# Post-norm transformer layer on one core: the sixteen value matmuls of four heads in one piece, ahead of the slot's transposes

## The chip, the cores and the metric

The kernel runs on one core of a Trainium2 chip. The metric is device time in microseconds (us). The kernel before took 2736.14 us (median of three runs, 2735.24 to 2736.19). The engines named below are TensorE (PE; its weight loads are listed apart as PEld), VectorE (DVE), ScalarE (ACT), GpSimd (POOL) and SyncE (SP, which issues the DMAs).

## The reference

Eight sequences of 512 tokens, 512 channels, fp32:

```python
x = _layernorm(x + attention(x, w_qkv, w_o))     # 16 heads of 32 channels, causal softmax
x = _layernorm(x + feed_forward(x, gate, up, down))  # 4096 wide, 4-bit weights with scales per 32
# attention: probs = softmax(mask(q @ k.T / sqrt(32))); attn = probs @ v; out = attn @ w_o.T
# feed_forward: (gelu(x @ Wg.T) * (x @ Wu.T)) @ Wd.T
```

Only the product of probabilities and values is touched by the change.

## The kernel before

The attention half handles one sequence ("batch", b = 0 to 7) after the other, and each batch in 16 slots, one per head. A slot is software-pipelined: in slot s PE computes the scores of head s, DVE masks them and takes the row maximum (line 665), ACT does the exponentials one slot later (line 553), POOL divides by the row sums two slots later (line 733), PE transposes the probabilities three slots later (line 434), and four slots later they are multiplied with the values. The values are done for four heads together (a group), so only every fourth slot has them: slots 3, 7, 11 and 15 of a batch (slot 3 has the last group of the batch before).

Within a slot PE runs through four steps k = 0 to 3. A step issues, in this order: the scores of query tile k; a quarter of the slot's projection (q, k, v of this or the next batch, or the output projection of the batch before, in slots 6 to 9); in a slot with values the four matmuls of key tile k (one per head); and the transposes of key tile k. Key tile k holds 128 keys and the 512 - 128 k queries that see them, so the four steps' value matmuls have 512, 384, 256 and 128 columns. The four heads of a step write four separate sets of 32 rows of one PSUM bank (`tile_position=(0, HD * j)`): each uses a quarter of the array's columns, and the four run beside each other. All other matmuls use the full array.

The transposed probabilities go through two PSUM banks: even key tiles are copied to SBUF (pT) by DVE (line 674), odd ones by ACT (line 561; the profile shows ACT's copies at the helper's line 509). The semaphores `t_free[0]` and `t_free[1]` count these copies, `t_writable(use)` and `t_taken(use)` give the counts to wait for, and `pv_done` counts finished value steps (line 448), which the copies wait for (lines 560 and 673) before they overwrite pT. In the kernel before, step k of the values waits only for the copy of key tile k of the preceding slot (line 442).

Each engine executes its own queue in program order. ACT's order within slot s (lines 544 to 585) is: for each k the exponential of query tile k of head s - 1, and for odd k the copy of the transposed key tile k; behind step 1 of slots 6 to 9 it converts a quarter of the next batch's activations to the high half of a split (`x_part`, line 562). The first two quarters are loaded by SP at the end of slot 5 (lines 359 to 361), behind the write of the stacked keys of slot 3, the reads of the stacked queries and the load of the residual rows (y).

The feed-forward half (lines 778 to 1753) follows; its first pieces are already started by `follow` beside the last batch and beside the sixteen slots after it, which finish the last batch.

Of the kernel before, what the change touches and what calls it, by code (L numbers as in the profile page):

```python
# [96 lines left out]
def attention_phase(nc, bank, xT_dram, x_dram, wqkvT, woT, tri, ident_dram, x1_dram, x1T_dram, qk_dram, feed_forward):  # L97
# [183 lines left out]
    def batches(body):  # L281
# [8 lines left out]
        scores_masked=(s_masked, BATCH * HEADS * TT + CREDIT),  # L290
        projected=(proj_done, use_base(BATCH - 1, True, True) + uses_before(OUT_SLOT, True, True, False)),
        stacked=(qk_written, BATCH * KC * 16),
        values_done=(pv_done, BATCH * GROUPS * TT),
        values_free=(a_split, BATCH * GROUPS),
        outputs_free=(proj_free, use_base(BATCH, False, True) + TT + CREDIT),
        transposes_free=[(t_free[t % 2], t_taken(x1T_use(BATCH, t, False))) for t in (TT - 2, TT - 1)],
# [3 lines left out]
    with block as block:  # L300
# [94 lines left out]
        @block.tensor  # L395
        def _(pe):
            def project(use, parity, kind, n, c):

                if c == 0:
                    pe.wait_ge(proj_free, use + 1)  # L400
                if kind in "qk":
                    out, left, right = proj_bank[parity][:, :], (w_h, w_l), (x_h, x_l)
                    cols = slice(0, SEQ)
                    first = "qk".index(kind) * HID + n * P
                    rows = slice(first, first + P)
                elif kind == "out":
                    out, left, right = proj_bank[parity][:, :], (a_h, a_l), (wo_h, wo_l)
                    rows, cols = slice(n * P, (n + 1) * P), slice(0, HID)
                else:
                    out, left, right = proj_bank[parity][:, 0:HID // 2], (x_h, x_l), (w_h, w_l)  # L410
                    first = 2 * HID + (HID // 2 if kind == "v_second" else 0)
                    rows, cols = slice(n * P, (n + 1) * P), slice(first, first + HID // 2)
                passes = ((0, 0), (0, 1), (1, 0))
                for i, (l, r) in enumerate(passes):
                    last = pe.matmul(out, left[l][:, c, rows], right[r][:, c, cols],
                                     start=(c == 0 and i == 0), stop=(c == KC - 1 and i == 2))
                if c == KC - 1:
                    last.then_inc(proj_done, 1)

            def scores(b, s, k):  # L420

                use = (b * HEADS + s) * TT + k
                pe.wait_ge(s_masked, use + 1)
                g, st = s % 4, s // 4 % 2
                n = max(P * (k + 1), FULL_RATE)
                pe.matmul(s_bank[k % 2][:, 0:n], q_st[:, st, g, k * P:(k + 1) * P], k_st[:, st, g, 0:n],  # L426
                          start=True, stop=True).then_inc(s_done, 1)

            def transpose_probs(use, count, h, k):
                if k == 0:  # L430
                    pe.wait_ge(norm_done, count * TT + TT)
                pe.wait_ge(t_free[k % 2], t_writable(use))
                for i in range(k, TT):
                    last = pe.transpose(t_bank[k % 2][:, (i - k) * P:(i - k + 1) * P],  # L434
                                        probs[:, h % 4, PCOL[i] + k * P:PCOL[i] + (k + 1) * P], ident[:])
                last.then_inc(t_done, 1)

            def values(use, count, c, k):

                if k == 0 and count >= 2:  # L440
                    pe.wait_ge(a_split, count - 1)
                pe.wait_ge(t_free[k % 2], t_taken(use))
                n = SEQ - k * P
                for j in range(4):
                    last = pe.matmul(o_bank[c % 2][HD * j:HD * j + HD, k * P:SEQ], v_rows[:, k, 4 * c + j, :],  # L445
                                     pT[:, j, TCOL[k]:TCOL[k] + n], start=k == 0, stop=k == TT - 1,
                                     skip_group_check=True, tile_position=(0, HD * j))
                last.then_inc(pv_done, 1)

            def transpose_x1(use, t):  # L450

                pe.wait_ge(t_free[t % 2], t_writable(use))
                for c in range(KC):
                    first = c // 2 * 256 + c % 2
                    last = pe.transpose(t_bank[t % 2][:, c * P:(c + 1) * P], y[:, t, first:first + 255:2], ident[:])  # L455
                last.then_inc(t_done, 1)

            pe.wait_ge(x_split, KC)
            for use, (kind, c) in enumerate(FIRST):

                pe.wait_ge(w_split, {"q": 1, "k": 2, "v_first": 3}[kind])
                for j in range(KC):
                    project(use, use % 2, kind, c, j)
            pe.wait_ge(const_loaded, 32)

            def body(b, cur, prev, nxt):
                base, todo = use_base(b, cur, prev), projections(cur, prev, nxt)
                for s in range(SLOTS):
                    if cur and s % 4 == 0:
                        c = s // 4  # L470
                        pe.wait_ge(stack_loaded[c % 2], b * 256 + (c // 2 + 1) * 128)
                    if cur and s == 4:
                        pe.wait_ge(proj_free, base + 2)
                    if cur and s == 12:
                        pe.wait_ge(proj_free, base + uses_before(OUT_SLOT, cur, prev, nxt) + 2)
                    pieces = [(kind, n, use, c) for kind, n, use, _ in todo.get(s, []) for c in range(KC)]
                    t_head, v_head = head_in(b, s, LAG_T, cur, prev), head_in(b, s, LAG_PV, cur, prev)
                    for k in range(TT):
                        if cur:
                            scores(b, s, k)  # L480
                        for kind, n, use, c in pieces[k * len(pieces) // TT:(k + 1) * len(pieces) // TT]:
                            if b == 0 and c == 0 and s < OUT_SLOT:
                                pe.wait_ge(w_split, {"q": 4, "k": 5, "v_second": 6}[kind])
                            if b == 1 and s == OUT_SLOT and c == 0:
                                pe.wait_ge(w_split, len(PIECES))
                            if s == OUT_SLOT:

                                pe.wait_ge(a_split, b * GROUPS - (GROUPS - 1 - c))
                            if s == NEXT_SLOT:
                                pe.wait_ge(x_split, b * KC + (KC + 1 + c))  # L490
                            project(base + use, use % 2, kind, n, c)
                        if v_head and v_head[1] % 4 == 3:
                            values(t_use(b, s - 1, k, cur, prev), v_head[0] // 4, v_head[1] // 4, k)
                        if t_head:
                            transpose_probs(t_use(b, s, k, cur, prev), *t_head, k)
                    for t in x1T_tiles(s, cur):
                        if prev:
                            pe.wait_ge(x1_done, b * TT - (TT - 1 - t))
                            transpose_x1(x1T_use(b, t, cur), t)
                    follow(start, b, s)  # L500

            start, rest = follower["tensor"](pe)
            batches(body)
            rest()

        @block.scalar
        def _(act):
# [33 lines left out]
            def body(b, cur, prev, nxt):  # L541
                base, todo = use_base(b, cur, prev), projections(cur, prev, nxt)
                sent = b * 8 + 4
                for s in range(SLOTS):
                    e_head, t_head = head_in(b, s, LAG_EXP, cur, prev), head_in(b, s, LAG_T, cur, prev)
                    for k in range(TT):
# [8 lines left out]
                        if t_head and k % 2:  # L555
# [1 line left out]
                            n = SEQ - k * P  # L557
                            act.wait_ge(t_done, t_use(b, s, k, cur, prev) + 1)
                            if count >= 4:
                                act.wait_ge(pv_done, (count // 4 - 1) * TT + k + 1)  # L560
                            copy(pT[:, h % 4, TCOL[k]:TCOL[k] + n], t_bank[1][:, 0:n]).then_inc(t_free[1], 1)
                        if k == 1 and OUT_SLOT <= s < NEXT_SLOT and nxt:
                            if s == OUT_SLOT:
# [14 lines left out]
                    group = group_in(b, s, cur, prev)  # L578
                    if group:
                        count, c = group  # L580
                        act.wait_ge(pv_done, (count + 1) * TT)
                        if c == 0 and prev:

                            act.wait_ge(proj_done, base + uses_before(NEXT_SLOT, cur, prev, nxt))
                        copy(a_h[:, c, :], o_bank[c % 2][:, :]).then_inc(a_high, 1)
# [7 lines left out]
        def _(dve):  # L593
# [52 lines left out]
            def body(b, cur, prev, nxt):  # L646
                base, todo = use_base(b, cur, prev), projections(cur, prev, nxt)
                for s in range(SLOTS):
# [6 lines left out]
                    for k in range(TT):  # L655
# [12 lines left out]
                        if t_head and k % 2 == 0:  # L668
# [1 line left out]
                            n = SEQ - k * P  # L670
                            dve.wait_ge(t_done, t_use(b, s, k, cur, prev) + 1)
                            if count >= 4:
                                dve.wait_ge(pv_done, (count // 4 - 1) * TT + k + 1)
                            dve.tensor_copy(pT[:, h % 4, TCOL[k]:TCOL[k] + n], t_bank[0][:, 0:n]).then_inc(t_free[0], 1)
                        for kind, n, use, high in split_after(todo, s, k):
                            if kind == "out":
                                add_residual(b, base + use, use % 2, n)
                            else:

                                if kind == "v_second" and n == 0 and prev:  # L680
                                    dve.wait_ge(pv_done, b * (GROUPS * TT))
                                if kind == "v_first" and n == 0:
                                    dve.wait_ge(pv_done, (b * GROUPS + 2) * TT)
                                project_low(base + use, high_base(b) + high, use % 2, kind, n)
                        if s == NORM_SLOT and k == 1 and prev:

# [1124 lines left out]
```

## Time and profile before

| | us |
|---|---|
| median of the timed runs | 2736.14 |
| the profiled execution | 2737.44 |
| its span, first to last instruction | 2735.6 |
| mean granted TensorE clock in it | 0.989 of full speed |

| engine | busy us | share of the span | instructions |
|---|---|---|---|
| PE | 2662.8 | 97% | 13314 |
| PEld | 2140.6 | 78% | 13314 |
| DVE | 1558.8 | 57% | 3224 |
| ACT | 1104.9 | 40% | 2518 |
| POOL | 824.5 | 30% | 992 |

A row of the timeline has a start, a length, the engine, the line, what is written and read, and a count where equal neighbours are merged; in brackets stands the idle time ahead of it and what ended it. A PE row's length includes the time in which the result drains through the array, so rows of one engine overlap; the distance from start to start is the pace. An fp32 value matmul of the source stands as two rows. A row of a window has its bounds and length, the busy us of PE, PEld, DVE, ACT and POOL (each with its instructions in brackets), the granted share of PE's clock (1.00 is 2.4 GHz, 0.50 is 1.2 GHz), the share of the DMA engines and GB/s. A row of waits has who waited for whom, the us in total, how often, and the longest.

### The profile page before, as it was taken

Reading aid. Unit: us, or ns where it says so; the run is one execution under the profiler, and the core shown is the slowest. Engines: PE = TensorE matmul, PEld = TensorE weight load, DVE = VectorE, ACT = ScalarE, POOL = GpSimd, SP = SyncE. Lnnn points to the kernel's source line nnn. Section 1 sums busy time; section 2 is a strip of 40 time slices with the busy share of each in tenths; the row PEclk is TensorE's granted clock in tenths of the full one; section 3 lists DMA queues with packets and bytes.
Section 4 is the critical chain, followed back from the end, with each engine's and each line's share of the span. In section 5 each row is a group of like instructions: output and inputs, shape, how many; then the busy total and the mean of one; then the engine's idle time right before and its main releaser. Section 6 shows DMA issues by size and latency. Waiting matters only on the chain.

```text
span 2735.6 us, 37714 instructions
## 1 busy us (share of the span) xinstructions
PE 2662.8 (97%) x13314; PEld 2140.6 (78%) x13314; DVE 1558.8 (57%) x3224; ACT 1104.9 (40%) x2518; POOL 824.5 (30%) x992
## 2 busy tenths in 40 slices
PE   7999999999878999999999999999999999999998
PEld 6677777777556888888888888888888888888886
DVE  5677777777777888886433333643333364333334
ACT  4666666666634544444222222322222232222221
POOL 1444444444533343443211111321111132111112
PEclk9999999999889999999999999999999999999999
DMA  8676767686547565565554344355334435433441
GB/s 236 162 196 167 211 176 199 159 215 175 140 140 302 203 223 216 193 227 196 202 220 156 139 164 182 139 201 220 156 139 164 182 139 201 190 156 138 164 183 47
DMA packets 143086, 493.52 MB, mean 180 GB/s; under 512 B 11569, under 2 KB 48561, under 8 KB 118321
## 3 DMA queue, kind: packets, MB, share of 16 engines
q1 hardware_dynamic: 142896, 491.11, 52.3%
q8 instruction: 106, 1.74, 0.3%
q14 instruction: 84, 0.68, 0.1%
HBM read 356.84 MB, written 134.22 MB: 180 GB/s over the span
## 4 chain that ended last, share of the span: by engine, by line
PE 69%; DVE 2%; issue 1%; DMA 1%; POOL 1%; ACT 0%; SPq 0%; POOLq 0%; DVEq 0%; ACTq 0%
PE bank L1033 23%; PE bank L1032 23%; PE bank L1031 23%; DMA scale<-up_scales 1%; PE bank L445 0%; PE bank L434 0%; POOL probs L733 0%; DVE bstats L1478 0%; DVE acc L1421 0%; PE bank L426 0%; PE bank L455 0%; DVE bits L1381 0%; DVE hid L1440 0%; DVE wd L1410 0%; SPq L912 0%
## 5 line engine op out<-in xcount | busy, mean ns | idle before, releaser
L1640 POOL TENSOR_TENSOR inter_l<-hid,inter_h 128x512 fp32r<-128x512 f32 x256 | 336.5, 1315 | 1370.8 <-ACT inter_h L1162 1370.8
L1421 DVE TENSOR_TENSOR acc<-acc,bank 128x512 f32<-128x512 f32 x512 | 350.2, 685 | 332.2 <-PE bank L1033 322.6
L1031 PE MATMUL bank<-wd,inter_h 128*128 128x512 f32 x1024 | 400.1, 391 | 2.9 <-DVE acc L1421 2.8
L1033 PE MATMUL bank<-wd,inter_l 128*128 128x512 f32 x1024 | 399.4, 390 | 0.0
L1032 PE MATMUL bank<-wd,inter_h 128*128 128x512 f32 x1024 | 399.4, 390 | 0.0
L733 POOL TENSOR_SCALAR probs<-probs,row_inv 128x128 f32<-128x128 f32 (+3 forms) x512 | 264.1, 535 | 385.2 <-DVE row_inv L654 385.2
L1031 PE MATMUL bank<-bx_h,wg 128*128 128x512 f32 x896 | 351.6, 392 | 12.9 <-DVE wg L1405 5.7
L1440 DVE TENSOR_TENSOR hid<-hid,bank 128x512 f32<-128x512 f32 x192 | 131.9, 687 | 399.7 <-PE bank L1033 398.1
L1032 PE MATMUL bank<-bx_l,wg 128*128 128x512 f32 x896 | 350.7, 391 | 0.0
L1033 PE MATMUL bank<-bx_h,wg 128*128 128x512 f32 x896 | 350.7, 391 | 0.0
L1031 PE MATMUL bank<-bx_h,wu 128*128 128x512 f32 x896 | 349.4, 390 | 0.9 <-DVE wu L1405 0.9
L1032 PE MATMUL bank<-bx_l,wu 128*128 128x512 f32 x896 | 349.1, 390 | 0.0
L1033 PE MATMUL bank<-bx_h,wu 128*128 128x512 f32 x896 | 349.1, 390 | 0.0
L553 ACT ACTIVATE probs<-probs,neg_max 128x128 f32<-128x128 f32 (+3 forms) x512 | 281.3, 555 | 0.0
L665 DVE CUSTOM_DVE_ANT_0 probs<-bank,mask 128x128 f32<-128x128 f32 (+3 forms) x512 | 244.9, 482 | 50.0 <-PE bank L426 46.5
L434 PE MATMUL bank<-ident,probs 128*128 128x128 f32 x1280 | 234.5, 283 | 17.5 <-POOL probs L733 8.8
L434 PEld LDWEIGHTS bank<-ident,probs 128*128 128x128 f32 x1280 | 157.8, 142 | 119.8 <-issue 61.5
L1162 ACT ACTIVATE inter_h<-hid 128x512 fp32r<-128x512 f32 x256 | 160.6, 628 | 217.9 <-PE bank L1033 120.0
L1031 PEld LDWEIGHTS bank<-wd,inter_h 128*128 128x128 f32 x1024 | 192.6, 188 | 44.9 <-DVE acc L1421 5.0
L1230 ACT ACTIVATE hid<-bank 128x512 f32<-128x512 f32 x192 | 114.7, 597 | 271.1 <-PE bank L1033 198.7
L1033 PEld LDWEIGHTS bank<-wd,inter_l 128*128 128x128 f32 x1024 | 192.6, 188 | 39.9
L426 PE MATMUL bank<-k_st,q_st 128*128 128x256 f32 (+2 forms) x512 | 210.9, 412 | 13.2 <-DVE neg_max L665 8.0
(139 smaller groups left out, 4412.2 us busy)
## 6 DMA issues: line engine op xcount, KB each, us to landing
wg<-w_scratch SPq DMA_DIRECT2D x48, 1792.0 KB, 9.1
wu<-w_scratch SPq DMA_DIRECT2D x48, 1792.0 KB, 13.0
wd<-w_scratch SPq DMA_DIRECT2D x48, 1024.0 KB, 4.9
q_st<-qk_scratch SPq DMA_DIRECT2D x128, 256.0 KB, 5.0
k_st<-qk_scratch SPq DMA_DIRECT2D x128, 256.0 KB, 7.1
w_scratch<-wg SPq DMA_DIRECT2D x16, 1792.0 KB, 9.5
w_scratch<-wu SPq DMA_DIRECT2D x16, 1792.0 KB, 6.4
qk_scratch<-q_stage SPq DMA_DIRECT2D x32, 512.0 KB, 2.6
```

Of the source, the lines that this page charges most:

```text
L426: pe.matmul(s_bank[k % 2][:, 0:n], q_st[:, st, g, k * P:(k + 1) * P], k_st[:, st, g, 0:n], start=True, stop=True).then_inc(s_done, 1)
L434: last = pe.transpose(t_bank[k % 2][:, (i - k) * P:(i - k + 1) * P], probs[:, h % 4, PCOL[i] + k * P:PCOL[i] + (k + 1) * P], ident[:])
L553: act.activation(p, p, ACT.Exp, bias=neg_max[:, h % 4, k:k + 1], scale=-1.0, accum_out=row_sum[:, h % 4, k:k + 1]).then_inc(exp_done, 1)
L665: dve.tensor_tensor_reduce(probs[:, s % 4, PCOL[k]:PCOL[k] + n], s_bank[k % 2][:, 0:n], mask[:, SEQ - n:SEQ], -SCALE, 3.0e38, ALU.add, ALU ...
L733: pool.tensor_scalar(p, p, row_inv[:, h % 4, k:k + 1], 1.0, ALU.mult, ALU.mult).then_inc(norm_done, 1)
L1031: pe.matmul(out, a(0), b(0), start=start, stop=False, skip_group_check=True)
L1032: pe.matmul(out, a(0), b(1), start=False, stop=False, skip_group_check=True)
L1033: return pe.matmul(out, a(1), b(0), start=False, stop=stop, skip_group_check=True)
L1162: return act.activation(out, in_, ACT.Copy)
L1421: dve.tensor_tensor(a, a, d_bank[n % 2][:, :], ALU.add).then_inc(d_added, 1)
L1440: dve.tensor_tensor(h, h, u_of(m, t), ALU.mult).then_inc(hid_done, 1)
L1640: pool.tensor_tensor(inter[1][:, m, t, :], hid[:, 2 * m + t, :], f32(inter[0][:, m, t, :]), ALU.subtract).then_inc(inter_split, 1)
```

## The change

The function `values` no longer takes a step: it waits for the last copies of both banks of the preceding slot, and then issues the sixteen matmuls of a group in order of the key tile. It is called once, at step 0, ahead of that step's transposes and behind its scores and projection pieces. `pv_done` counts groups instead of steps, and all who wait for it are adapted.

```diff
-            def values(use, count, c, k):
+            def values(use, count, c):
-                if k == 0 and count >= 2:
+                if count >= 2:
                     pe.wait_ge(a_split, count - 1)
-                pe.wait_ge(t_free[k % 2], t_taken(use))
-                n = SEQ - k * P
-                for j in range(4):
-                    last = pe.matmul(o_bank[c % 2][HD * j:HD * j + HD, k * P:SEQ], v_rows[:, k, 4 * c + j, :],
-                                     pT[:, j, TCOL[k]:TCOL[k] + n], start=k == 0, stop=k == TT - 1,
-                                     skip_group_check=True, tile_position=(0, HD * j))
+                for i in range(2):
+                    pe.wait_ge(t_free[i], t_taken(use + 2 + i))
+                for k in range(TT):
+                    n = SEQ - k * P
+                    for j in range(4):
+                        last = pe.matmul(o_bank[c % 2][HD * j:HD * j + HD, k * P:SEQ], v_rows[:, k, 4 * c + j, :],
+                                         pT[:, j, TCOL[k]:TCOL[k] + n], start=k == 0, stop=k == TT - 1,
+                                         skip_group_check=True, tile_position=(0, HD * j))
                 last.then_inc(pv_done, 1)
...
-                        if v_head and v_head[1] % 4 == 3:
-                            values(t_use(b, s - 1, k, cur, prev), v_head[0] // 4, v_head[1] // 4, k)
+                        if v_head and v_head[1] % 4 == 3 and k == 0:
+                            values(t_use(b, s - 1, 0, cur, prev), v_head[0] // 4, v_head[1] // 4)
                         if t_head:
                             transpose_probs(t_use(b, s, k, cur, prev), *t_head, k)
...
-                                act.wait_ge(pv_done, (count // 4 - 1) * TT + k + 1)
+                                act.wait_ge(pv_done, count // 4)
...
-                        act.wait_ge(pv_done, (count + 1) * TT)
+                        act.wait_ge(pv_done, count + 1)
...
-                                dve.wait_ge(pv_done, (count // 4 - 1) * TT + k + 1)
+                                dve.wait_ge(pv_done, count // 4)
...
-                                    dve.wait_ge(pv_done, b * (GROUPS * TT))
+                                    dve.wait_ge(pv_done, b * GROUPS)
...
-                                    dve.wait_ge(pv_done, (b * GROUPS + 2) * TT)
+                                    dve.wait_ge(pv_done, b * GROUPS + 2)
```

## Rows read from the trace of the kernel before

**Rows 1.** Windows of the attention half and of its end (columns above).

```profile
60.00:690.00 630.00, 621.76 (x4246) 466.65 (x4244) 463.10 (x1523) 393.79 (x1260) 276.28 (x490) 1.00 0.70 186
...
700.00:800.00 100.00, 78.45 (x400) 53.64 (x400) 70.61 (x168) 51.58 (x129) 50.71 (x62) 0.85 0.38 108
```

**Rows 2.** Timeline of PE: first scores of slots 7, 8 and 9, batch 3.

```profile
329.52 0.36 PE L426 MATMUL bank<-k_st,q_st 128*128 128x256 f32 x1
...
337.36 0.36 PE L426 MATMUL bank<-k_st,q_st 128*128 128x256 f32 x1
...
341.88 0.36 PE L426 MATMUL bank<-k_st,q_st 128*128 128x256 f32 x1
```

**Rows 3.** Timeline of PE around the values of step 0 in slot 7.

```profile
329.96 0.40 PE L415 MATMUL bank<-wo_l,a_h 128*128 128x512 f32 x1
330.19 0.40 PE L415 MATMUL bank<-wo_h,a_l 128*128 128x512 f32 x1
330.52 0.64 PE L445 MATMUL bank<-pT,v_rows 128*32 128x512 f32 x4
330.97 0.61 PE L445 MATMUL bank<-pT,v_rows 128*32 128x512 f32 x4
331.51 0.66 PE L434 MATMUL bank<-ident,probs 128*128 128x128 f32 x4
```

**Rows 4.** The last group's values: a window of it, timelines of PE and PEld.

```profile
763.20:767.60 4.40, 4.40 (x33) 1.39 (x32) 4.33 (x7) 2.16 (x4) 1.63 (x3) 0.50 0.33 113
...
763.25 4.50 PE L445 MATMUL bank<-pT,v_rows 128*32 128x512 f32 x32
...
764.11 0.20 PEld L445 LDWEIGHTS bank<-pT,v_rows 128*32 128x32 f32 x4 [0.66 <-ACT pT L509]
```

**Rows 5.** Timelines of ACT and PE: copy of key tile 3, values, slot 3.

```profile
308.25 0.28 ACT L509 ACTIVATE pT<-bank 128x128 f32<-128x128 f32 x1 [0.66 <-PE bank L434]
...
308.96 0.64 PE L445 MATMUL bank<-pT,v_rows 128*32 128x512 f32 x4
```

**Rows 6.** ACT's waits, 60 to 620 us; timelines of ACT and PE, slots 6 to 7.

```profile
ACT x_h L509 <- DMA xs<-xT: 19.1, 7, 4.4
...
331.07 0.63 ACT L509 ACTIVATE x_h<-xs 128x512 fp32r<-128x512 f32 x1 [2.91 <-DMA xs<-xT]
332.91 0.25 ACT L509 ACTIVATE pT<-bank 128x128 f32<-128x128 f32 x1
...
239.93 0.63 ACT L509 ACTIVATE x_h<-xs 128x512 fp32r<-128x512 f32 x1 [1.73 <-DMA xs<-xT]
512.45 0.63 ACT L509 ACTIVATE x_h<-xs 128x512 fp32r<-128x512 f32 x1 [4.39 <-DMA xs<-xT]
...
67.40 0.63 ACT L509 ACTIVATE x_h<-xs 128x512 fp32r<-128x512 f32 x1 [2.06 <-DMA xs<-xT]
...
66.25 1.07 PE L445 MATMUL bank<-pT,v_rows 128*32 128x512 f32 x8
```

**Rows 7.** PE's waits, 60 to 690 us; timeline of PE, batch 0, slots 7 and 8.

```profile
PE bank L426 <- DVE neg_max L665: 2.5, 7, 0.7
PE bank L434 <- ACT pT L509: 1.7, 2, 0.9
...
73.08 0.39 PE L426 MATMUL bank<-k_st,q_st 128*128 128x256 f32 x1 [0.94 <-DMA k_st<-qk_scratch]
```

**Rows 8.** Timeline of SP's issues in slots 4 and 5; a window.

```profile
317.59 0.34 SPq L318 DMA_DIRECT2D qk_scratch<-k_stage  x1
...
318.00:331.00 13.00, 13.00 (x98) 11.41 (x96) 11.30 (x37) 6.85 (x22) 6.01 (x12) 1.00 1.02 266
```

**Rows 9.** Timeline of PE at two idle times; the window behind the first.

```profile
859.96 0.50 PE L1031 MATMUL bank<-bx_h,wg 128*128 128x512 f32 x1 [2.19 <-ACT bank L1162]
...
860.61:864.03 3.42, 3.42 (x10) 2.64 (x9) 3.42 (x5) 1.87 (x3) 0.45 (x1) 0.50 0.49 195
...
775.62 0.50 PE L415 MATMUL bank<-wo_h,a_h 128*128 128x512 f32 x1 [1.81 <-DVE y L640]
```

More of the change, by code:

```diff
@@ L292, in attention_phase @@
         stacked=(qk_written, BATCH * KC * 16),
-        values_done=(pv_done, BATCH * GROUPS * TT),
+        values_done=(pv_done, BATCH * GROUPS),
         values_free=(a_split, BATCH * GROUPS),
```

## The prediction, made before the run

> **What bounds the kernel now.** I read the page first: TensorE (PE) is busy 97% of the span, the next engine 57%. Then the windows by stage: from 60 to 690 us, nearly all of the attention half, PE shows 99% at full clock, and only from about 700 us on does that share fall to 78% with a mean clock of 0.85 [rows 1]. The chain of waits on the page names mostly feed-forward lines, which the change leaves alone; but all of that starts after the attention half, so a microsecond taken out of PE's instruction stream before 700 us should arrive at the end, and one taken out after 700 us mostly should not. The third view is the timeline of PE alone, read from the first score matmul of one slot to that of the next: a slot without values takes 4.52 us (337.36 to 341.88), slot 7 with values 7.84 (329.52 to 337.36) [rows 2]. The values thus cost 3.32 us of PE time a group. The fourth is the timeline of ScalarE (ACT), because the change makes PE wait earlier for an ACT copy.
>
> **The change part by part. What it removes.** A group of values is sixteen matmuls in source, thirty-two in the trace (two rows each), which run in quartets of four heads, each head in its own quarter of the array. In a block of the present kernel the last full-width matmul starts at 330.19, the quartets at 330.52 and 330.97, and the transpose at 331.51 [rows 3]. Full-width matmuls follow each other at 0.23 (329.96 to 330.19), so entering the block costs 0.33 - 0.23 = 0.10. A quartet of 512 columns takes 0.45; the second one should give way at 331.42, so leaving costs 0.09 and a little more in the first transpose. How long would one merged block be? The last group of all (slot 3 after the last batch) has no transposes beside it and already runs as 32 rows in one piece, at half clock [rows 4]: it begins at 763.25, and at 764.11, when the second quartet takes over and the first one's weights are done with, the loads for the third start. So a quartet of 512 columns takes 0.86 there, at full clock 0.43, which leaves 0.02 of the 0.45 above as a fixed part. Two quartets each of 512, 384, 256 and 128 columns then take 2 x 0.43 x 2.5 + 8 x 0.02 = 2.31 us. The four separate blocks cost 3.32, so one entry and exit is (3.32 - 2.31) / 4 = 0.25, and merging saves three of them: 0.75 a group. From below, the visible part alone (0.10 + 0.09) gives 0.57; from above, without the fixed 0.02 inside a merged block, 0.91. I take 0.75, the one made from a whole slot.
>
> The page "TensorE: Matmul & The Clock Gate" of the Trainium skill (Part 3, the mechanism) speaks against this: it says that a weight load overlaps running matmuls only when it goes to another row group, and these quartets differ in columns alone, so each inner boundary between key tiles would show its load. The trace disagrees: the four loads at 764.11 are for the next key tile, and the block shows PE busy without a pause, 4.40 us of 4.40 [rows 4]. By that rule three boundaries a group would each lose some 0.15 us (an estimate from the 0.20 us of that load row, at half clock), and the gain would be 0.30.
>
> **Which groups count.** There are 32. Key tiles moved forward pass the slot's scores, projection pieces and transposes; their order among themselves stays, no DMA is moved, and the steps behind then run at the pace of an ordinary slot, which DVE and ACT keep up with (4.52, rows 2). Slots 3, 11 and 15 of the full batches have PE at its limit: 21 groups, 21 x 0.75 = 15.7 us. In batch 7 from slot 7 on, and after it, PE waits for others [rows 1], and the last group is already in one piece: four groups at nothing (if they did count: another 2 us). The wait on pv_done in the copies of ACT and DVE becomes coarser, but the transposes those copies read now stand behind the whole group on PE, which hides it. The seven groups in slot 7 of batches 0 to 6 are apart.
>
> **The wait it adds.** Values now need all four copies of the preceding slot's transposes before the first matmul; until now the copy of key tile 3 (ACT's) was needed only at step 3. In slots 3, 11 and 15 it is early: in slot 3 it starts at 308.25, ends at 308.53, and values start at 308.96 [rows 5], 0.4 us to spare. That distance hangs on PE's own last transpose, so it stays. In slot 7 it is not. In slot 6, ACT first converts a part of the next batch's activations (x_h), and these come by DMA: in batch 3 ACT stood idle 2.91 us until 331.07, did two exponentials, and copied tile 3 at 332.91 to 333.16 [rows 6]. Values started at 330.52 [rows 3]. So in the changed kernel they start at about 333.22: 2.70 us late, 0.21 less than ACT's own wait. Behind that wait stand, in order, all of the slot's remaining PE work, then DVE's copies and ACT's. ACT's seven such waits sum to 19.1 [rows 6]; batch 0 has 2.06 of them (that at 67.40). Six batches: 17.0 - 6 x 0.21 = 15.7 us, from 1.5 (batch 2, wait 1.73) to 4.2 (batch 5, 4.39). Part of that lateness is paid already: PE waited 0.9 once for ACT's copy and 0.7 for DVE behind it [rows 7], so 1.6 comes off. These six slots: 15.7 - 1.6 - 6 x 0.75 = +9.6 us. In batch 0 the copy ends as long behind x_h, at 67.40 + 2.09 = 69.49, and values started at 66.25 [rows 6]: +3.3, less 0.75, less the 0.8 that PE waited there (the other wait of the 1.7) delays what was ready at 73.08 - 0.94 = 72.14 to 73.9, and the k_st load that set 73.08 [rows 7] hides all but 0.9.
>
> Does the load come earlier with the faster kernel? Its issue stands on SP's queue behind the k_stage write at 317.59 [rows 8], which hangs on the end of slot 3, and from there to the values of slot 7 PE has 12.9 us of work without values. The DMA engines are at 1.02 over 318 to 331 [rows 8], so the landing is set by bytes. Both ends of the distance move together: I take the waits as they are.
>
> **TensorE's clock.** PE now stands still in slot 7: in batch 3 from 330.19 + 0.40 to 333.22, 2.6 us, and by the ACT waits some 1.4 to 4.1 us elsewhere. The trace has two neighbours: an idle of 2.19 before 859.96 was followed by 3.4 us at half clock (1.2 GHz), one of 1.81 before 775.62 by none [rows 9]. The six average 15.7 / 6 = 2.6, above the first. A stretch of 3.42 at half rate loses 1.7 us. All seven: 11.9; none: 0. Some idles are shorter than both neighbours, and PE is full on either side of all of them, so I take four: +6.8.
>
> **Sum.** -15.7 (21 groups) + 9.6 + 0.9 (slot 7) + 6.8 (clock) = +1.6 us. The profiled execution took 2737.44 us (span 2735.6), 1.3 more than the median 2736.14, so the sum on the profile is 2739.0, and the forecast 2737.7, call it 2738: no change that can be measured. A measurement of this kernel can tell about 0.2%, 5.5 us.
>
> **The rivals.**
> 1. Clean gain. The load lands earlier in relation to PE than in this profile, or PE's idle never lowers the clock. With no clock loss alone: 2736.14 - 5.2 = 2731. With half of slot 7's waits gone too, those slots come to 15.7 / 2 - 1.6 - 4.5 = +1.8 and batch 0 to nothing: 2736.14 - 15.7 + 1.8 = 2722; with all of them gone 28 x 0.75 = 21 less, 2715. For it: ACT's waits spread from 1.7 to 4.4, so the landing is not rigid. Against: each of the seven batches has the wait. Chance 0.17.
> 2. Slower, by one mechanism: the wait for ACT's copy in slot 7, which the clock multiplies. If every one of the seven idles drops it, and two stay down for a second stretch, 9 x 1.7 = 15.3 replaces 6.8: +10.1, 2746. It decides from six drops on (+5.0). For it: the first of the two idles [rows 9], and the mean of the new ones above it. Against: from 60 to 690 us the granted clock reads 1.00 now, with PE's waits of up to 0.9 [rows 1, 7]. Chance 0.27.
> 3. The saving isn't there: the four loads of each new key tile show at the three inner boundaries of a merged block. The load row of 0.20 at half clock [rows 4], some 0.15 at full clock, leaves 0.75 - 0.45 = 0.30 a group; 28 x 0.45 = 12.6 goes: 2750. Against it are the same rows, where such loads are covered. Chance 0.03. This is the rule of the page named above.
> 4. The forecast, near balance: 0.53.
>
> **How the numbers follow.** The forecast's own range is 2731 to 2742 and is all "same" but for a tenth on each side. Faster by over 0.2%: rival 1 mostly, 0.15 + 0.04 = 0.19. Slower: most of rivals 2 and 3, 0.25 + 0.05 = 0.30. Same: 0.51. The range 2728 to 2747 leaves out the ends of rival 1 and all of 3.
>
> **What would show it.** In the changed profile: slots 3, 11 and 15 shorter by 0.75 (7.83 to about 7.1) with values as 32 rows in one piece of 2.3 to 2.6 us; slot 7 of batches 1 to 6 longer than now, near 9.7 on average, with PE idle "by ACT pT" ahead of the values; the granted clock at 0.5 for about four stretches between 60 and 620 us; slots 1, 2, 10, 12 unchanged. Wrong would be: no idle in slot 7, slots 3 shorter by under 0.5, or DVE falling behind in the slots that follow values.

## The result, and the profile after

The changed kernel takes 2740.51 us (median of 22 runs) against 2736.62 us for the kernel before on the same chips. The ratio is 1.0014, with a 95% interval of 1.0008 to 1.002: 3.9 us slower, and under the 0.2% that the prediction called no change. 2738 was forecast. One run of each kernel lay far above the others (13463 and 2973 us) and is in no range or interval given here. The profiled execution of the changed kernel is one of its longest, 2747.11 us with a span of 2745.3; that of before took 2737.44 (2735.6). So the two traces show the same gains and losses as the medians do, but with a loss some 6 us larger.

The page's first part shows no trace of it; the shares are within one point of those of before:

```profile
PE 2649.5 (97%) x13314; PEld 2158.7 (79%) x13314; DVE 1555.7 (57%) x3224; ACT 1104.6 (40%) x2518; POOL 825.0 (30%) x992
```

The timeline of PE in slot 3 of batch 3 (columns as before; `values` now stands on line 448) shows the gain:

```profile
309.26 0.36 PE L426 MATMUL bank<-k_st,q_st 128*128 128x256 f32 x1
...
310.26 2.36 PE L448 MATMUL bank<-pT,v_rows 128*32 128x512 f32 x32
312.55 0.66 PE L434 MATMUL bank<-ident,probs 128*128 128x128 f32 x4
...
316.23 0.36 PE L426 MATMUL bank<-k_st,q_st 128*128 128x256 f32 x1
```

The 32 rows stand in one piece, and the slot lasts 6.97 us from scores to scores (309.26 to 316.23); a slot with values took 7.84 [rows 2]. Over the 4.52 of a slot without values a group now costs 2.45 us instead of 3.32: 0.87 saved. (Over the 21 groups outside slot 7 that the prediction counted, the two traces differ by 17.9 us, 0.85 a group.) The weight loads of the same piece show why it is more than the 0.75 forecast ("issue" is time in which an engine waited for nothing that the profile shows):

```profile
310.25 0.16 PEld L448 LDWEIGHTS bank<-pT,v_rows 128*32 128x32 f32 x8 [0.37 <-issue]
310.71 0.13 PEld L448 LDWEIGHTS bank<-pT,v_rows 128*32 128x32 f32 x4 [0.30 <-issue]
311.14 0.13 PEld L448 LDWEIGHTS bank<-pT,v_rows 128*32 128x32 f32 x4 [0.30 <-issue]
311.46 0.13 PEld L448 LDWEIGHTS bank<-pT,v_rows 128*32 128x32 f32 x4 [0.19 <-issue]
```

Each set of four loads goes out as one quartet of matmuls takes over from another. From the first to the second quartet it is 0.45, as in [rows 3]; then 0.43 (310.71 to 311.14) and, for 384 columns, 0.32. The fixed 0.02 is paid once in a piece, not at each quartet.

The same view of slot 7 in batch 3, and ACT's timeline ahead of it, show the loss:

```profile
329.96 0.36 PE L426 MATMUL bank<-k_st,q_st 128*128 128x256 f32 x1
...
330.63 0.40 PE L415 MATMUL bank<-wo_h,a_l 128*128 128x512 f32 x1
334.59 4.05 PE L448 MATMUL bank<-pT,v_rows 128*32 128x512 f32 x32 [3.57 <-ACT pT L512]
338.58 0.66 PE L434 MATMUL bank<-ident,probs 128*128 128x128 f32 x4
...
342.26 0.36 PE L426 MATMUL bank<-k_st,q_st 128*128 128x256 f32 x1
```

```profile
332.36 0.63 ACT L512 ACTIVATE x_h<-xs 128x512 fp32r<-128x512 f32 x1 [3.76 <-DMA xs<-xT]
334.19 0.26 ACT L512 ACTIVATE pT<-bank 128x128 f32<-128x128 f32 x1
```

ACT waits 3.76 us for the load (2.91 in [rows 6]), its copy of key tile 3 ends at 334.45, and PE's values start 0.14 later. PE stands idle for 3.57 us, and then the piece takes 4.05 us instead of 2.36, because the clock has fallen. The windows give the granted clock (third figure from the end) of the attention half, and of three of the stretches at half clock, in batches 0, 3 and 5:

```profile
60.00:640.00 580.00, 551.19 (x3834) 436.17 (x3833) 418.68 (x1382) 355.24 (x1139) 254.24 (x446) 0.98 0.69 181
68.69:75.52 6.83, 5.75 (x38) 2.94 (x39) 0.65 (x4) 1.81 (x8) 2.88 (x5) 0.50 0.45 100
334.93:338.34 3.41, 3.41 (x29) 1.62 (x24) 0.00 (x0) 0.40 (x2) 1.83 (x4) 0.50 0.28 89
519.25:526.07 6.82, 5.79 (x38) 2.94 (x39) 0.70 (x4) 1.76 (x8) 2.83 (x5) 0.50 0.26 69
```

Before, the granted clock read 1.00 from 60 to 690 us [rows 1]. The waits of PE and of ACT (who waited for whom: sum, times, longest) between 60 and 700 us add up:

```profile
PE bank L448 <- ACT pT L512: 23.6, 7, 4.7
...
ACT x_h L512 <- DMA xs<-xT: 23.5, 7, 4.9
```

Slot 7 by batch, read from such rows (a merged slot without the wait has its values 1.0 us behind its first scores and ends 5.98 us after the values' start; in batch 0, which has no batch before it to project, 4.64 us after, as the trace of the early loads below has it):

| batch | slot 7 before | after | idle ahead of the values | from the values' start to the slot's end | clock fell |
|---|---|---|---|---|---|
| 0 | 7.14 | 10.84 | 3.23 | 7.23 | yes, twice as long |
| 1 | 8.50 | 8.67 | 1.61 | 5.99 | no |
| 2 | 7.83 | 11.00 | 2.28 | 7.66 | yes |
| 3 | 7.83 | 12.30 | 3.57 | 7.67 | yes |
| 4 | 7.83 | 13.06 | 4.50 | 7.50 | yes |
| 5 | 8.91 | 14.54 | 4.73 | 8.75 | yes, twice as long |
| 6 | 7.83 | 10.75 | 3.71 | 5.98 | no |

The slots without values of batches 1 to 6 keep their old length within 0.04 us. What batches 0 to 6 lose is there at the end: batch 7 starts 9.3 us later in this trace, and the span is 9.7 us longer.

### The profile page after: what moved, and what is told of

Same layout as the page of the kernel before. It is cut to its first block, busy times and chain, and to the rows that moved or that the text cites. A ratio compares the mean times of both kernels' runs of the same rounds, so it can differ in the third digit from the quotient of the medians.

```text
span 2745.3 us, 37716 instructions
## 1 busy us (share of the span) xinstructions
PE 2649.5 (97%) x13314; PEld 2158.7 (79%) x13314; DVE 1555.7 (57%) x3224; ACT 1104.6 (40%) x2518; POOL 825.0 (30%) x992
## 4 chain that ended last, share of the span: by engine, by line
PE 68%; DVE 2%; issue 1%; DMA 1%; POOL 0%; ACT 0%; SPq 0%; POOLq 0%; DVEq 0%; ACTq 0%
PE bank L1034 23%; PE bank L1035 23%; PE bank L1036 23%; DMA scale<-up_scales 1%; PE bank L448 0%; PE bank L434 0%; POOL probs L736 0%; DVE bstats L1481 0%; DVE acc L1424 0%; DVE bits L1384 0%; DVE hid L1443 0%; DVE wd L1413 0%; PE bank L458 0%; SPq L915 0%; PE bank L426 0%
## 5 line engine op out<-in xcount | busy, mean ns | idle before, releaser
L1034 PEld LDWEIGHTS bank<-wd,inter_h 128*128 128x128 f32 x1024 | 192.2, 188 | 44.5 <-DVE acc L1424 4.6
L1035 PEld LDWEIGHTS bank<-wd,inter_h 128*128 128x128 f32 x1024 | 192.4, 188 | 39.6
```

Source lines behind the costliest of these rows:

```text
L1034: pe.matmul(out, a(0), b(0), start=start, stop=False, skip_group_check=True)
L1035: pe.matmul(out, a(0), b(1), start=False, stop=False, skip_group_check=True)
```

## The experiments

The theory: each merged group saves 0.87 us of array switching; the change loses in slot 7 alone, by the early wait for ACT's copy, which hangs on the load of the next activations, and by the clock that falls in that wait. The rivals: the loss is spread over all merged groups (A), ACT is late by its own order of work (C), the clock costs nothing (D), the cure is worth as much without the change (E). Rivals B and F to H belong to one experiment each and are stated there. Each kernel was timed in turn with the kernel before on the same chip.

**Merged in slots 3, 11 and 15 alone** (from the kernel before; `pv_done` counts steps as there):

```diff
+            def pieces_at(s, k):
+                if s != OUT_SLOT + 1:
+                    return (0, 1, 2, 3) if k == 0 else ()
+                return (k,)
...
-                        if v_head and v_head[1] % 4 == 3:
-                            values(t_use(b, s - 1, k, cur, prev), v_head[0] // 4, v_head[1] // 4, k)
+                        if v_head and v_head[1] % 4 == 3 and pieces_at(s, k):
+                            uses = [t_use(b, s - 1, i, cur, prev) for i in range(TT)]
+                            values(uses, v_head[0] // 4, v_head[1] // 4, pieces_at(s, k))
```

> Merged in slots 3, 11 and 15 alone; slot 7 keeps a key tile's values in each step, with its own wait. My theory (each merged group saves PE the switching of the array, 0.87 us by the changed kernel's slot 3, and the change loses only in slot 7, by the early wait for ACT's copy and by the clock that falls in it): 21 x 0.87 = 18.3 us under the kernel before, about 2718, no half clock between 60 and 620 us. Rival A (DVE and ACT fall behind in every slot whose values are in one piece, so the loss is spread over all of them): at most a quarter better than the changed kernel, 2735 or more. Rival B (the gain comes from the earlier end of the values in slot 7 as well): 2722 to 2726.

Measured: 2719.19 us against 2736.54, ratio 0.9937 (0.9924 to 0.9949): 17.4 us faster where 18.3 were expected. The window shows the full clock again:

```profile
60.00:630.00 570.00, 561.64 (x3933) 440.87 (x3932) 431.30 (x1423) 367.93 (x1176) 259.23 (x458) 1.00 0.72 190
```

Rival A falls: 21 of the 28 merged groups carry a gain and no loss. Rival B falls too, as all five runs (2717 to 2720 us) lie below its 2722 to 2726. ACT's waits for the load are about as long as before (20.5 us in all), and slot 7 still takes 7.83 in batches 1 to 3 and 6, and 8.58 and 9.08 in batches 4 and 5: in four pieces all but 2.0 us of the lateness of these six batches is hidden.

**Merged in slot 7 alone** (the same, with `s == OUT_SLOT + 1`).

> Merged in slot 7 alone; slots 3, 11 and 15 as before. My theory: it has the whole loss and only 7 of 28 savings, so 18.3 us over the changed kernel, about 2759, with half clock in four to seven stretches between 60 and 620 us. Rival A (loss spread over all groups): within 6 us of the kernel before, 2737 to 2743.

Measured: 2756.89 us, ratio 1.0079 (1.0065 to 1.0093): 20.4 us slower, where about 2759 was expected. The two halves of the change add up to +3.0 us, the whole measured +3.9. PE's wait is all there, and the clock falls in four of the seven places (batches 3 to 6):

```profile
PE bank L452 <- ACT pT L517: 20.4, 7, 4.4
```

**Early loads.** The changed kernel, with the load issued at the end of slot 2 in SP's order, three slots earlier:

```diff
+                    if s == 2 and nxt:
+                        for c in (0, 1):
+                            load_x(b + 1, c)
-                    if OUT_SLOT <= s + 1 < NEXT_SLOT and nxt:
-                        for c in (0, 1) if s + 1 == OUT_SLOT else (s + 2 - OUT_SLOT,) if s + 2 < NEXT_SLOT else ():
+                    if OUT_SLOT < s + 1 < NEXT_SLOT and nxt:
+                        for c in (s + 2 - OUT_SLOT,) if s + 2 < NEXT_SLOT else ():
                             load_x(b + 1, c)
```

> The changed kernel, with the first two loads of the next batch's activations issued at the end of slot 2 instead of slot 5. My theory: ACT no longer waits in slot 6, so its copy of key tile 3 is in time and the wait and the clock loss both go; 28 x 0.87 = 24.4 us and the 2.4 us that the kernel before paid for the same lateness: about 2710. Rival A: no effect on the loss, 2737 to 2741. Rival C (ACT's copy is late by its own order of work, not by the load): between 2725 and 2740, with ACT's wait for the load gone and PE's wait for ACT's copy still there.

Measured: 2713.51 us, ratio 0.9917 (0.9904 to 0.9931): 23.0 us faster than before, 27 faster than the changed kernel, and 3.5 short of the 2710 expected. The load now lands sooner after its issue, too. These rows of DMA issues (KB each, median us from issue to landing) are of batch 3, first two of the changed kernel, then one of this one:

```profile
y<-x SPq DMA_DIRECT2D x1, 1024.0 KB, 10.2
...
xs<-xT SPq DMA_DIRECT2D x2, 256.0 KB, 10.9
...
xs<-xT SPq DMA_DIRECT2D x2, 256.0 KB, 3.9
```

In the changed kernel the load stands on the queue behind the 1 MB of y, here ahead of it; that this is what makes it land sooner is likely and not shown. PE's timeline in slot 7 of batch 3 is that of any merged slot, 6.99 us, with no idle and at full clock:

```profile
319.01 0.36 PE L429 MATMUL bank<-k_st,q_st 128*128 128x256 f32 x1
...
320.01 2.36 PE L451 MATMUL bank<-pT,v_rows 128*32 128x512 f32 x32
...
326.00 0.36 PE L429 MATMUL bank<-k_st,q_st 128*128 128x256 f32 x1
```

The late landing of the load is the cause of the lateness in batches 1 to 6; the order of work on ACT was left as it is, so rival C in its strict form falls. Only in batch 0 does PE still wait for ACT's copy (1.1 us), though ACT waits for no load there: for that batch rival C fits.

**PE kept at work in the wait.**

```diff
                 if count >= 2:
                     pe.wait_ge(a_split, count - 1)
+                for _ in range(fill):
+                    pe.matmul(o_bank[c % 2][:, :], w_h[:, 0, 0:P], w_h[:, 0, 0:SEQ], start=True, stop=True)
```

`fill` is 10 in slot 7 of batches 0 to 6, and 0 elsewhere.

> The changed kernel, with ten extra full-width matmuls of weights (2.3 us, their product is overwritten) ahead of the values of slot 7 in batches 0 to 6, behind the wait for the bank and in front of the wait for the copies. It takes none of the wait away, and only keeps PE working in it. My theory, by which the clock takes part of the loss: the granted clock stays at 1.00 in most of the seven places, and 5 to 10 us come back, about 2732. Rival D (the half clock costs nothing, as PE is ahead anyway): no change, 2740, or slower by the extra work where the wait is shorter than 2.3 us.

Measured: 2732.73 us, ratio 0.9984 to the kernel before (0.9975 to 0.9993): 7.8 us less than the changed kernel's median, with 70 more matmuls. PE's timeline of slot 7 in batch 3, and ACT's waits:

```profile
327.31 2.45 PE L444 MATMUL bank<-w_h 128*128 128x512 f32 x10
329.86 2.36 PE L450 MATMUL bank<-pT,v_rows 128*32 128x512 f32 x32
...
ACT x_h L515 <- DMA xs<-xT: 14.0, 7, 2.6
```

The clock stayed up in all seven places, and the piece takes 2.36 us. But the loads also landed earlier in this profile (14.0 us of ACT's waits, 23.5 in the changed kernel's), and why is not known; so the 7.8 us can't all be put down to the clock. Its price is better read from the table above: in batches 2 to 5 the rest of slot 7 took 7.50 to 8.75 us instead of 5.98, 7.7 us in sum, while in batches 1 and 6, where the clock stayed up, it took 5.99 and 5.98. With slot 7 merged alone the four slots with a fall took 7.44 to 7.66, 6.4 us in sum. Rival D falls by that.

**The early loads without the change.** The same edit in the kernel before.

> The kernel before, with the early loads alone (issued at the end of slot 2). My theory: with values in four pieces PE reaches the late copy only after some 4 us of other work, so the lateness is hidden but for two or three waits: 2 to 3 us faster than before, about 2734. Rival E (the early load is worth as much by itself, and the merge adds little to it): 2715 to 2725.

Measured: 2733.11 us against 2734.26, ratio 0.9996 (0.9988 to 1.0005): no difference that can be told. Rival E falls. The expected 2 to 3 us are not shown either, though with an interval that reaches 3.3 us faster they aren't excluded. The profiled execution is the longest of the eleven (2737.76 us), so a loss in it need not be in the median: slot 7 of batch 4 lost 5.2 us there, by the other load of that stretch, the residual rows (y). The timelines of DVE and PE:

```profile
422.14 0.69 DVE L643 TENSOR_TENSOR y<-bank,y 128x512 f32<-128x512 f32 x1 [4.56 <-DMA y<-x]
...
424.31 0.69 PE L429 MATMUL bank<-k_st,q_st 128*128 128x384 f32 x1 [2.32 <-DVE neg_max L668]
```

DVE waited 4.56 us for y, PE 2.32 us for DVE, and here too the clock fell behind it. Whether the early loads make y later is not shown. DVE's waits for y between 60 and 690 us add up to 7.1, 9.3 and 7.3 us in the three kernels with the early loads, and to 1.4 to 5.7 us in the other eight, which speaks for it; in this profile one batch lost time by it, and a second (batch 5) 0.26 us.

**Two pieces instead of four or one** (slots 3, 11 and 15; slot 7 as before): `return {0: (0, 1), 2: (2, 3)}.get(k, ())`.

> Slots 3, 11 and 15 with the values in two pieces (key tiles 0 and 1 in step 0, 2 and 3 in step 2), slot 7 as before. My theory (each piece costs one entry and exit of the array's column mode, 0.87 / 3 = 0.29 us): two of three savings are kept, 21 x 0.58 = 12.2 us under the kernel before, about 2724. Rival F (what counts is that values stand ahead of the transposes, whose copies then come in an undisturbed row): nearly nothing is kept, 2730 to 2736.

Measured: 2725.66 us, ratio 0.9969 (0.9958 to 0.998): 8.6 us faster where 12.2 were expected. PE's timeline of slot 3 in batch 3:

```profile
302.44 0.37 PE L426 MATMUL bank<-k_st,q_st 128*128 128x256 f32 x1
303.43 1.71 PE L452 MATMUL bank<-pT,v_rows 128*32 128x512 f32 x16
...
309.70 0.36 PE L426 MATMUL bank<-k_st,q_st 128*128 128x256 f32 x1
```

The slot takes 7.26 us, 0.58 less than 7.84: 0.29 for each entry and exit saved, as with one piece (0.87 for three). The switch scales with the number of pieces, and rival F falls. Of the 3.6 us that are missing, 2.4 lie in slot 7 in this profile, left in four pieces: in batches 1 to 6 it lost 4.2 us over 7.83 a slot, against 1.8 in the trace of before, as the loads landed late again (ACT waited 22.3 us). The rest is within the interval. The page "TensorEngine Tiling (Array Packing)" of the Trainium skill, section Key Properties, says that a change of the tiling mode drains TensorE; the 0.29 us is what a change there and back costs in this kernel, whatever it consists of, as no run here shows a drain by itself.

**One piece, but each key tile waits for its own copy alone.**

```diff
-                for i in range(2):
-                    pe.wait_ge(t_free[i], t_taken(use + 2 + i))
                 for k in range(TT):
+                    pe.wait_ge(t_free[k % 2], t_taken(use + k))
```

> The changed kernel, but inside the one piece each key tile waits for its own copy alone. My theory: key tile 3's first matmul lies some 2.1 us behind key tile 0's, so a lateness in slot 7 shows only as far as it exceeds 2.1 us: of the 21 us in the changed kernel's profile 8 or 9 stay, of 16 us (the loads of the kernel before) 4, and one or two falls of the clock: 2716 to 2725. Rival G (the order alone brings the loss, wherever the wait stands): 2737 to 2741.

Measured: 2720.07 us, ratio 0.9939 (0.9924 to 0.9953). PE's waits:

```profile
PE bank L447 <- ACT pT L511: 6.6, 5, 2.4
```

Of some 20 us of lateness (ACT waited 19.3 and 1.6) 6.6 are left in front of the values, with one fall of the clock. So moving the waits inside the piece brings 18 of the 27 us that the early loads bring over the changed kernel (14.2 under its own runs of before, and the 3.9); the order is not at fault, and rival G falls. The 2716 to 2725 that was expected holds.

**ACT's conversion behind its copy.**

```diff
-                        if k == 1 and OUT_SLOT <= s < NEXT_SLOT and nxt:
+                        if k == (3 if s == OUT_SLOT else 1) and OUT_SLOT <= s < NEXT_SLOT and nxt:
```

> The changed kernel, with ACT's conversion of the first part of the next activations in slot 6 moved behind its copy of key tile 3 (loads where they were). My theory: the copy is then bound to PE's last transpose alone, the wait in slot 7 and the clock loss go, and the conversion's own wait lies in ACT's slack: about 2713, as with the early loads. Rival C (ACT still runs late, now with its exponentials and its copy of key tile 1 in slot 7): 2718 to 2730, with PE waiting at that slot's transposes instead.

Measured: 2715.43 us, ratio 0.9933 (0.992 to 0.9946), where about 2713 was expected. ACT's wait for the load is down to what its own slack doesn't take:

```profile
ACT x_h L512 <- DMA xs<-xT: 6.8, 7, 2.2
```

PE waits 0.6 us for ACT's copy, once. But slot 7 of batches 1 to 3, 5 and 6 takes 7.14 to 7.91 us instead of 6.99: rival C is right in a small part, and ACT's later work still comes late by a few tenths.

**All three cures.**

> The changed kernel with all three cures: early loads, ACT's conversion in slot 6 behind its copy, and each key tile waiting for its own copy. My theory: any one of the first two already takes the whole wait of slot 7 away, so they don't add up: 2711 to 2714, as with the early loads alone (2713.5). Rival H (each cure takes a part): 2705 to 2709.

Measured: 2710.53 us against 2735.92, ratio 0.9905 (0.9888 to 0.9921). That is 25 us faster than before and, against its own runs of before, 2 us better than the early loads alone; the two intervals overlap, so whether the cures add anything to each other (rival H) is not settled. The trace shows one place where they may: PE's 1.1 us wait in batch 0 is gone.

## Why the prediction was right, point by point

- **What bounds the kernel: right.** Time taken out of PE's stream before 700 us arrived at the end nearly whole: the 21 groups are 17.9 us shorter in the trace, and 17.4 were measured.
- **The saving of a group: 0.75 forecast, 0.87 measured in one slot, 0.85 on average.** The term mis-sized is the fixed 0.02 of a quartet, charged eight times; within a piece it is paid once. The upper bound given, without it, was 0.91. Rival 3 of the prediction falls: each set of four loads, 0.13 us together, lies beside the running quartet at every boundary inside the piece, and starts keep the pace of the columns. So the rule on weight loads that the prediction took from the Trainium skill's page "TensorE: Matmul & The Clock Gate" (Part 3, the mechanism), an overlap only with another row group, doesn't hold here; the same section also lets a load be pulled ahead into a background weight buffer, which these rows don't contradict.
- **Which groups count: right.** Slots 3, 11 and 15 gain in each batch, and DVE and ACT keep up behind a merged group.
- **The wait it adds: right in place and cause, too small for the profiled execution.** In batch 0 the values started 3.3 us late, as forecast (the 0.9 that the prediction carries over from there should be 0.8 by its own figures, 73.9 - 73.08); slots 7 and 8 of that batch together grew by 4.5 us, of which 2.6 are the clock's (7.23 instead of 4.64). 15.7 us were forecast for batches 1 to 6; the values there started 20.8 us late, as the loads landed later than in the trace of before (ACT's waits 23.5 instead of 19.1). The timed runs spread wider as well, 2734 to 2747 us for the changed kernel, 2731 to 2740 for the kernel before; that the load is why is likely and not shown. The part that the kernel before had paid already (1.6) agrees with its slots: 8.50 and 8.91 in batches 1 and 5 are 1.8 us over 7.83.
- **The clock: right in kind, too small for the profiled execution.** Four falls were forecast at 1.7 us, 6.8 in all. Here five of seven waits had one, two of them twice as long, and they cost 7.7 us in batches 2 to 5 and 2.6 in batch 0. With slot 7 merged alone there were four, for 6.4 us. That not every wait would have one was right too: an idle of 3.71 us (batch 6) has none, one of 2.28 (batch 2) has.
- **The sum.** For the medians: +1.6 forecast, +3.9 measured. Measured apart, slots 3, 11 and 15 gain 17.4 us where 15.7 were forecast, and slot 7, its seven savings included, loses 20.4 where 17.3 were (9.6 + 0.9 + 6.8). The two errors, 1.7 and 3.1 us, have opposite signs, so it is partly luck that the sum came this near.
- **The rivals.** Rival 1 (the clean gain) didn't happen by itself, but is what the early loads bring: 23 us, where 21 were worked out for "all waits gone". Rival 2 (+10.1) comes near the profiled execution, +9.7 us, though not by the count: it had seven falls, two of them long, where five were found. The median of all runs doesn't bear it out.

## What to carry to other kernels

When instructions are put together to save a switch, their waits are put together too, and all of them then hang on the latest. Look for the latest releaser (what ends the wait) of each instance, not of the typical one: here three groups of four had 0.4 us or more to spare, and the fourth was 1.6 to 4.7 us late, by a DMA that another engine waited for. A wait that lands on an engine at its limit costs more than its length when the clock falls behind it, so move the releaser first (an earlier load here), and merge then: the merge and the early load bring 23 us together, while the merge alone cost 4 and the load alone brought nothing that can be measured.

## What was not expected

The load of the next activations, issued at the same place, took from 8.5 to 12.4 us to land in batches 1 to 6 of these kernels' profiles, and ACT's seven waits for it 14.0 to 23.5 us; issued ahead of y it took 3.8 to 4.7. What sets the spread is open; the kernel with values in four pieces hid nearly all of it. And the fall of the clock isn't told by the length of the idle alone: 3.71 us without one, 2.28 us with one, in the same trace.
